# Eight rooms in place of four for raw gate and up weights in a fused attention and feed-forward kernel

## The chip, the cores and the metric

The kernel runs on the 8 cores of one Trainium2 chip. Each core takes one batch item (256 rows of 1024) and all weights; the cores exchange nothing, and each reads the whole weight stream from memory for itself. A time is that of the slowest core, in device microseconds (us). Engines: PE is TensorE, DVE VectorE, ACT ScalarE, POOL GpSimd, SP SyncE, which here only issues DMAs.

## What is computed

```python
x = x + jnp.tanh(g_xattn[0]) * autocorrelation(_layernorm(x), ctx, ctx)
x = x + jnp.tanh(g_ffn[0]) * ffn(_layernorm(x))

def autocorrelation(Q, K, V):            # 8 heads of 128 columns, L = 256
    corr = ifft(fft(q) * conj(fft(k))).real
    w, idx = top_k(corr, 11); w = softmax(w)
    out = sum_i w_i * v[min(idx_i + pos, L - 1)]

def ffn(x):                              # D = 1024, I = 2752
    x = x * rsqrt(mean(x * x) + EPS) * rmsnorm_weight
    q, s = _quant_act(x)                 # s = max|x| / 127 per token, q = round(x / s)
    Wgq, wsg = _quant_w(Wg)              # the same per row of the weights
    Wuq, wsu = _quant_w(Wu)
    gate = (q @ Wgq.T) * s * wsg.T
    up = (q @ Wuq.T) * s * wsu.T
    q2, s2 = _quant_act(silu(gate) * up)
    Wdq, wsd = _quant_w(Wd)
    return (q2 @ Wdq.T) * s2 * wsd.T
```

The weights arrive as float32 and are quantised on the chip, row by row, in every execution.

## The kernel before

**Units.** The weights come in 30 units. Units 0 to 20 hold 128 rows of the gate and the same 128 of the up matrix (1024 KB), unit 21 the last 64 of each (512 KB), units 22 to 29 are down units 0 to 7, 128 rows of 2752 (1376 KB). Each passes through five engines:

- SP loads the raw float32 rows (`load`, L418 to 427). Gate and up units go to four rooms of 2048 columns in the tile `raw`, unit u to room u % 4. Down units 0 and 4 go to a room of their own (`U_room`), the others to thirds of `raw`.
- DVE takes the largest absolute value of each row (`largest_rows`, L751), then scale and inverse (L768, L774).
- POOL multiplies and rounds in place (L497; for down units the first 1792 columns, L501, and ACT the rest, L600).
- PE transposes the rounded rows, in tiles of up to 8 blocks of 128, into one of four slots (L1113, L1120). A gate and up unit has two tiles, a down unit three.
- ACT copies a slot to `wT` or `wdT` as bf16 (L574), and PE multiplies: `gate_up` (L1235, 16 matmuls a unit), `down` (L1265).

**When a room is free.** `raw_before(u)` gives the number of tiles that PE must have transposed before unit u may be loaded: all of the last unit whose room overlaps. So unit 12 waits for unit 8, and so on. SP handles everything in one order, and an item that waits holds all behind it: units 0 to 4, the swaps of the second half's keys (`swap_keys`) and of the held spectra of half 0 (`swap_held`), units 5 to 8, `swap_held(1)`, the norm weights `w_rms` (L473), units 9 to 20, down unit 0 (22), 21, 23 to 29. The norm weights go to the room of `R` of the top-k search and wait for its last masked sum (`mask_done`).

**The first part (to about 100 us)** is the attention, in two halves of four heads: DFTs as matmuls, products on DVE, inverse DFT, DVE's search for the 11 largest, softmax, the spectra of the weights, and `aggregate(h, t)` for half h and rows t (L1168 to L1185). Among these steps the engines' programs have units 0 to 11 written in by hand. PE's order near the end is: units 5 and 6, the weight spectra of half 1, `aggregate(0, 1)`, unit 7, `aggregate(1, 0)`, `aggregate(1, 1)`, units 8 to 11. Then follow the second norm and the quantised tokens.

**The gate and up stage (about 104 to 170 us).** DVE does units 12 to 15, and then for each pair p of units its product `gate(p)` (L965, waits for PE's banks of units 2p and 2p + 1), followed by units up to `SCALED[p]` (unit 16 after pair 0, 17 and 18 after pair 1, 19 after 2, 20 and 21 after 3, down unit 0 after 4, and so on) and, after pairs 4 and 8, a maximum over a group of eight hidden blocks (L992). ACT applies silu (L705) and the up scale (L709), rounds its part of a down unit (L600) and copies slots. PE alternates `gate_up(i)` with transposes up to `TRANSPOSED_BY`. After the last pair DVE takes the maximum over all (L1012), scales and rounds the hidden values (L1036, L1041), and PE runs the down projection.

**Memory.** The tile `region` (24 x 1024 columns) is used twice: in the attention it holds the context `ck` (columns 0 to 2D), the spectra `KS` (2D to 6D) and `US` (6D to 10D), `PT` (10D), `S1_0` (12D), the folds (14D to 16D) and more; in the second part the hidden values, the transposed down weights and the tokens.

```python
SCALED = [17, 19, 20, 22, 23, 24, 25, 26, 26, 26, 26]
TRANSPOSED_BY = [14, 16, 18, 20, 21, 22, 23, 23, 23, 23, 24]
```

Of the kernel before, what the change touches and what calls it, by code (L numbers as in the profile page):

```python
# [16 lines left out]
P = 128  # L17
B, L, D, I = 8, 2 * P, 1024, 2752
# [18 lines left out]


UNITS = NI + NK
GU_SLOTS, WD_SLOTS = 4, 3  # L40
WD_RING = WD_SLOTS + 1
WD_SPLIT = 14 * P
LAST_SPLIT = 7 * P
# [105 lines left out]
def transposed_before(u, n):  # L149

    return TRANSPOSED.index((u, n))
# [22 lines left out]
def program(nc, io, out):  # L174
    ctx = ExitStack()
    with ctx:
# [63 lines left out]
        CR = heads(part(D))  # L240
        R_room = part(D)
        R = heads(R_room)
        w_rms = R_room
        W = heads(part(D))
        WT = halves(part(D))
        ODD = heads(part(HALF))
# [5 lines left out]
        hid, group_max = hid_room[:, 0:NI, :], hid_room[:, NI:, :]  # L252
        q2 = part(NI * L // 2).bitcast(BF16).rearrange("p (n l) -> p n l", n=NI)
        wdT = [part(NI * P // 2).bitcast(BF16).rearrange("p (n d) -> p n d", n=NI) for _ in range(WDT_SLOTS)]

        U_room = part(max(NT * D, I))
        U = U_room[:, 0:NT * D].rearrange("p (t d) -> p t d", t=NT)
# [109 lines left out]

        def raw_gu(u):

            at, n = (u % GU_SLOTS) * 2 * D, 2 if u < NI - 1 else 1  # L370
            return raw[:, at:at + n * D].rearrange("p (g d) -> p g d", g=n)

        def raw_wd(j):
            if j % WD_RING == 0:
                return U_room[:, 0:I]
            at = (WD_SLOTS - j % WD_RING) * I
            return raw[:, at:at + I]

        def raw_range(u):
            if u < NI:  # L380
                at = (u % GU_SLOTS) * 2 * D
                return at, at + (2 * D if u < NI - 1 else D)
            at = (WD_SLOTS - ((u - NI) % WD_RING or -1)) * I
            return at, at + I

        def raw_before(u):

            a0, a1 = raw_range(u)
            if u == NI:
                return TRANSPOSED.index(("q", NT - 1)) + 1  # L390
            over = [v for v in range(u) if raw_range(v)[0] < a1 and a0 < raw_range(v)[1]]
            return transposed_before(over[-1], len(tiles_of(over[-1])) - 1) + 1 if over else 0

        def full(eng, *name):

# [19 lines left out]
        @block.sync  # L415
        def _(sp):
            def load(u):
                if raw_before(u):  # L418

                    sp.wait_ge(slot_full, raw_before(u))  # L420
                if u < NI - 1:
                    sp.dma_start(raw_gu(u), io["wgu"][u]).then_inc(gu_in[u % GU_SLOTS], 16)
                elif u == NI - 1:
                    sp.dma_start(raw_gu(u)[:, 0, :], io["wgu_last"]).then_inc(gu_in[u % GU_SLOTS], 16)
                else:
                    j = u - NI
                    sp.dma_start(raw_wd(j), wd_d[j]).then_inc(wd_in[j % WD_RING], 16)

            def swap_keys():

                for i in range(2):
                    wait_emptied(sp, "k", 1, i)
                for to in (0, 64):
                    sp.dma_start(KS[1][to:to + 64, 1], KS[1][64 - to:P - to, 0]).then_inc(k_swapped, 16)

            def swap_held(h):

                for i in range(2):
                    wait_emptied(sp, "u", h, i)
                last = ck[P - 1:P, 1, h * HALF:(h + 1) * HALF]  # L440
                for dst, src in ((US[h][64:P, 1], US[h][0:64, 0]), (US[h][1:64, 1], US[h][65:P, 0]),
                                 (US[h][0:1, 1, 1], US[h][64:65, 0, 1]),

                                 (US[h][0:1, 1, 0], last)):
                    sp.dma_start(dst, src).then_inc(u_swapped[h], 16)

            for h in range(2):
                c = slice(h * HALF, (h + 1) * HALF)
                sp.dma_start(ck[:, :, c], c_d[:, :, c]).then_inc(ctx_in[h], 16)
                if h == 0:  # L450
                    sp.dma_start(const[:, 0:C_FWDS], io["const"][:, 0:C_FWDS]).then_inc(fwd_in, 16)
                    for t in range(NT):
                        for half in range(2):
                            d = slice(half * HALF, (half + 1) * HALF)
                            sp.dma_start(xl[:, t, d], x_d[:, t, d]).then_inc(x_in[t][half], 16)
                    sp.dma_start(const[:, C_FWDS:C_FWDU], io["const"][:, C_FWDS:C_FWDU]).then_inc(fwds_in, 16)
                    load(0)
                    load(1)
                    for first, end in ((C_IDENT, C_END), (C_FWDU, C_AGG)):
                        sp.dma_start(const[:, first:end], io["const"][:, first:end]).then_inc(const_in, 16)  # L460
            for n, name in enumerate(("g_x", "g_f")):
                sp.dma_start(gates[:, n:n + 1], io[name].partition_broadcast(P)).then_inc(gate_in, 16)
            for u in range(2, RMS_LOAD):
                if u == GU_SLOTS:
                    sp.dma_start(const[:, C_AGG:C_IDENT], io["const"][:, C_AGG:C_IDENT]).then_inc(agg_in, 16)
                load(u)
                if u == GU_SLOTS:
                    swap_keys()
                    swap_held(0)
            swap_held(1)  # L470

            sp.wait_ge(mask_done, 2 * HEADS)
            sp.dma_start(w_rms, io["w_rms"].partition_broadcast(P)).then_inc(rms_in, 16)  # L473
            for u in [*range(RMS_LOAD, DOWN_LOAD), NI, *range(DOWN_LOAD, NI), *range(NI + 1, UNITS)]:
                load(u)
                if u == NI + 3:

                    sp.wait_ge(row_scale_done, NI)
                    sp.dma_start(wsu_last[0:LAST, :], ws[LAST:P, NI - 1, 0:1]).then_inc(wsu_in, 16)
            tiles = [(j, 0, NT) for j in range(NK - 1)] + [(NK - 1, t, t + 1) for t in range(NT)]  # L480
            for n, (j, t0, t1) in enumerate(tiles):
                sp.wait_ge(out_done, n + 1)
                c = slice(j * P, (j + 1) * P)
                sp.dma_start(out_d[:, t0:t1, c], xl[:, t0:t1, c]).then_inc(result_out, 16)
            sp.wait_ge(result_out, 16 * len(tiles))

        @block.gpsimd
        def _(pool):
# [61 lines left out]
            pool.wait_ge(mean_sq_eps_done, 1)  # L550
            pool.tensor_tensor(r2, ms2, minus_half[:, :], ALU.pow).then_inc(rms_root_done, 1)
            for p in range(NI // 2 - 1):
                weights(SCALED[p - 1] if p else Q_AFTER + GU_SLOTS)
                for i in (2 * p, 2 * p + 1):

                    wait_emptied(pool, "gu", i)
                    pool.wait_ge(silu_done, i + 1)
                    pool.tensor_tensor(hid[:, i, :], hid[:, i, :], gs[p % 2][:, i % 2, :], ALU.mult).then_inc(hidden_done, 1)  # L558
# [10 lines left out]
        def _(act):  # L569
# [44 lines left out]
            def keys(h):  # L614
# [3 lines left out]
                if h == 0:  # L618
                    for i in range(2):
                        empty(KS[h][:, 1, i, :], "ks", h, i)  # L620

            def held(h):

                for i in range(2):
                    empty(US[h][:, 0, i, :], "u", h, i)
# [36 lines left out]
            weights(1)  # L662
            odd(0)
            keys(1)
            held(0)
            exponents(0)
            weights(2)
# [65 lines left out]
        def _(dve):  # L733
# [7 lines left out]
            def largest_rows(u):  # L741

                if u < NI:
                    dve.wait_ge(gu_in[u % GU_SLOTS], 16 * (u // GU_SLOTS + 1))
                    src = raw_gu(u)
                else:
                    j = u - NI
                    dve.wait_ge(wd_in[j % WD_RING], 16 * (j // WD_RING + 1))
                    src = raw_wd(j)
                n = 2 if u < NI - 1 else 1  # L750
                dve.tensor_reduce(am[:, u, 0:n], src, AX_X, ALU.max, apply_absolute_value=True).then_inc(row_max_done, 1)  # L751
# [169 lines left out]
            def normalised(t):  # L921

                dve.wait_ge(stats2_done, NT + t + 1)
                dve.bn_aggr(mv2[:, t, :], bn[:, 1, t, :, :]).then_inc(mean2_done, 1)
                dve.wait_ge(mean2_done, t + 1)
                dve.tensor_scalar(veps2[:, t:t + 1], mv2[:, t, 1:2], LN_EPS, None, ALU.add).then_inc(var2_done, 1)
                dve.scalar_tensor_tensor(out=U[:, t, :], in0=xl[:, t, :], scalar=mv2[:, t, 0:1], in1=w_rms[:, :],
                                         op0=ALU.subtract, op1=ALU.mult).then_inc(centred_done, 1)

            def largest_token(t):  # L930
# [20 lines left out]
            dve.tensor_tensor(sc, a, rs, ALU.mult).then_inc(round_scale_done, 1)  # L951
            dve.tensor_scalar(s_127, s, 1.0 / QMAX, None, ALU.mult).then_inc(scale_127_done, 1)

            weights(Q_AFTER + GU_SLOTS)

            def gate(p):

# [366 lines left out]
```

## Time and profile before

| What | Value |
|---|---|
| median of the 2 runs shown | 218.73 us (217.44 to 220.02) |
| the profiled execution, its own time | 215.48 us |
| its span, slowest core (3) | 213.2 us |
| spans of the eight cores | 208.9 to 213.2 us |
| mean granted TensorE clock of the cores | 0.919 to 0.943 |
| busy on core 3 | DVE 172.0, PE 166.1, ACT 115.6, POOL 106.1 us |
| moved by DMA on core 3 | 40.34 MB |

Rows of the trace are those of one execution on its slowest core. Times in them count from the start of the span; the execution's own time is 2.3 us longer than the span. The bracket at the end of a timeline row is the time that the engine sat idle before the instruction, and what ended the wait. PEclk is the granted clock as a share of full speed.

### The profile page before, as it was taken

To read this page: it belongs to the slowest core of one execution; us is meant where nothing else is said; L and a number is where in the kernel's file an instruction comes from. 1 tells how busy PE (TensorE), PEld (TensorE's weight loads), DVE (VectorE), ACT (ScalarE), POOL (GpSimd) and SP (SyncE) were. 2 spreads that over 40 slices of the span, in tenths; PEclk is the share of its full clock that TensorE was granted. 3 is DMA by queue.
4 is the path that set the end of the run, shared out by engine and by line. 5 is a ranking of instruction groups with operands and counts; after the bars stand their busy time and mean duration, and the time that the engine had idled before them with its cause. 6 is when DMAs were issued, how large, how long until landed. Compare 5 with 4: busy or idle time off the path is not lost.

```text
span 213.2 us, 3700 instructions; the slowest of 8 cores (208.9 to 213.2 us)
## 1 busy us (share of the span) xinstructions
PE 166.1 (78%) x1426; PEld 120.7 (57%) x1426; DVE 172.0 (81%) x272; ACT 115.6 (54%) x175; POOL 106.1 (50%) x97
## 2 busy tenths in 40 slices
PE   0273884969869799993399978992999568799994
PEld 0111842535724545462289966892788356688874
DVE  0486819999999986998999687499889889999643
ACT  2033170784406593039594989265996754069760
POOL 0011694008888099973189888572754200056600
PEclk9999696787969999999589999999699979999999
DMA  7899887490562394208987999929730249501131
GB/s 117 269 253 328 272 223 189 127 361 31 197 236 62 83 377 131 101 0 283 275 301 275 307 290 302 337 73 355 248 160 0 66 198 315 220 0 29 32 96 49
DMA packets 9473, 40.34 MB, mean 189 GB/s; under 512 B 1394, under 2 KB 3826, under 8 KB 5744
## 3 DMA queue, kind: packets, MB, share of 16 engines
q1 hardware_dynamic: 9456, 40.11, 58.6%
q8 instruction: 11, 0.18, 0.3%
q14 instruction: 6, 0.05, 0.1%
HBM read 37.49 MB, written 1.05 MB: 181 GB/s over the span
## 4 chain that ended last, share of the span: by engine, by line
DVE 45%; PE 22%; DMA 14%; issue 6%; ACT 5%; SPq 5%; POOL 2%; DVEq 0%; ACTq 0%
DVE am L751 14%; DMA raw<-in_wgu 9%; PE work L1265 8%; PE work L1235 6%; DMA raw<-in_wgu_last 5%; PE slots L1120 3%; DVE region L1036 3%; DVE ws L768 3%; DVE region L992 2%; DVE region L1041 2%; PE work L1168 2%; PE work L1184 2%; DVE region L834 1%; DVE am L757 1%; DVE M L829 1%
## 5 line engine op out<-in xcount | busy, mean ns | idle before, releaser
L751 DVE TENSOR_REDUCE am<-raw 128x2 f32<-128x2048 f32 (+2 forms) x28 | 67.0, 2395 | 11.9 <-DMA raw<-in_wgu 8.4
L497 POOL TENSOR_SCALAR raw<-raw,rw 128x1024 f32<-128x1024 f32 x43 | 47.5, 1120 | 37.0 <-DVE rw L774 37.0
L574 ACT ACTIVATE wT<-slots 128x1024 bf16<-128x1024 f16 x43 | 41.0, 1038 | 13.8 <-PE slots L1113 13.8
L1235 PE MATMUL work<-region,wT 128*128 128x256 bf16 (+1 forms) x352 | 41.6, 278 | 0.0
L1235 PEld LDWEIGHTS work<-region,wT 128*128 128x128 bf16 (+1 forms) x352 | 34.7, 100 | 4.5 <-issue 0.2
L1113 PE MATMUL slots<-ident,raw 128*128 128x128 f16 x344 | 23.9, 221 | 7.0 <-ACT ident L659 4.0
L1127 PE MATMUL work<-region,const 128*128 128x512 f32 x28 | 17.6, 768 | 14.5 <-DVE region L791 9.5
L1113 PEld LDWEIGHTS slots<-ident,raw 128*128 128x128 f16 x344 | 20.9, 99 | 13.6 <-DMA const<-in_const 4.8
L574 ACT ACTIVATE region<-slots 128x1024 bf16<-128x1024 f16 (+1 forms) x26 | 23.0, 954 | 5.6 <-PE slots L1120 5.4
L1265 PE MATMUL work<-region 128*128 128x128 bf16 (+1 forms) x352 | 24.1, 220 | 2.5 <-DVE region L1041 2.4
L1265 PEld LDWEIGHTS work<-region 128*128 128x128 bf16 (+1 forms) x352 | 20.3, 97 | 5.9 <-DVE region L1041 3.3
L612 ACT ACTIVATE region<-work 128x512 f32<-128x512 f32 x18 | 10.4, 596 | 22.2 <-PE work L1127 18.9
L705 ACT ACTIVATE region<-region,ws 128x256 f32<-128x256 f32 (+1 forms) x22 | 11.2, 510 | 15.6 <-DVE region L965 14.6
L1127 PEld LDWEIGHTS work<-region,const 128*128 128x128 f32 x28 | 6.1, 239 | 23.1 <-issue 14.7
L558 POOL TENSOR_TENSOR region<-region 128x256 f32<-128x256 f32 x20 | 14.4, 730 | 9.3 <-ACT region L709 9.2
L501 POOL TENSOR_SCALAR raw<-raw,rw 128x1792 f32<-128x1792 f32 (+1 forms) x6 | 10.8, 1801 | 7.5 <-DVE rw L774 7.5
L501 POOL TENSOR_SCALAR region<-region,rw 128x1792 f32<-128x1792 f32 x2 | 3.5, 1760 | 21.7 <-DVE rw L774 21.7
L1177 PE MATMUL work<-region,const 128*128 128x512 f32 x16 | 9.0, 714 | 2.8 <-DVEq L867 2.8
L768 DVE TENSOR_SCALAR ws<-am 128x2 f32<-128x2 f32 (+1 forms) x30 | 9.6, 319 | 1.0
L1120 PE MATMUL slots<-ident,raw 128*128 128x128 f16 (+1 forms) x132 | 10.1, 234 | 0.0
L528 POOL TENSOR_TENSOR region<-region 128x1024 f32<-128x1024 f32 x4 | 9.3, 2352 | 1.5 <-DVE region L864 1.5
L1120 PEld LDWEIGHTS slots<-ident,raw 128*128 128x128 f16 (+1 forms) x132 | 8.9, 106 | 2.0 <-issue 1.2
(111 smaller groups left out, 238.8 us busy)
## 6 DMA issues: line engine op xcount, KB each, us to landing
raw<-in_wgu SPq DMA_DIRECT2D x21, 1024.0 KB, 8.7
raw<-in_wd SPq DMA_DIRECT2D x6, 1376.0 KB, 7.9
region<-in_wd SPq DMA_DIRECT2D x2, 1376.0 KB, 10.4
region<-in_ctx SPq DMA_DIRECT2D x2, 512.0 KB, 11.4
xl<-in_x SPq DMA_DIRECT2D x4, 256.0 KB, 7.9
region<-region SPq DMA_DIRECT2D x4, 256.0 KB, 6.6
out<-xl SPq DMA_DIRECT2D x7, 128.0 KB, 1.8
region<-in_w_rms SPq DMA_DIRECT2D x1, 512.0 KB, 5.7
```

The costliest lines, as they stand in the source:

```text
L497: pool.tensor_scalar(raw_gu(u)[:, g, :], raw_gu(u)[:, g, :], rw[:, u, g:g + 1], LOW_MAGIC, ALU.mult, ALU.add).then_inc(rounded_by_pool, 1)
L501: pool.tensor_scalar(t, t, rw[:, u, 0:1], LOW_MAGIC, ALU.mult, ALU.add).then_inc(rounded_by_pool, 1)
L558: pool.tensor_tensor(hid[:, i, :], hid[:, i, :], gs[p % 2][:, i % 2, :], ALU.mult).then_inc(hidden_done, 1)
L574: act.activation(out_ap, src, ACT.Copy, bias=-HALF_MAGIC).then_inc(slot_free, 1)
L705: act.activation(t, t, ACT.Silu, scale=ws[0:n, i, 0:1]).then_inc(silu_done, 1)
L751: dve.tensor_reduce(am[:, u, 0:n], src, AX_X, ALU.max, apply_absolute_value=True).then_inc(row_max_done, 1)
L768: dve.tensor_scalar(ws[:, u:end, 0:n], am[:, u:end, 0:n], 1.0 / QMAX, 1e-8, ALU.mult, ALU.max).then_inc(row_scale_done, end - u)
L1113: mm = pe.transpose(dst[:, blk - b0, :], low(src), ident16[:, :])
L1120: mm = pe.transpose(dst[0:r, blk - b0, :], low(raw_wd(u - NI)[:, blk * P:blk * P + r]), ident16[:, :])
L1127: filled(pe.matmul(use(name, h, i), table(first, i), src[:, i, :], start=True, stop=True), name, h, i)
L1235: mm = pe.matmul(bank[0:n, g * L:(g + 1) * L], w, qT[:, k, :], start=(k == 0), stop=(k == NK - 1))
L1265: mm = pe.matmul(work[:, b, t * P:(t + 1) * P], q2[0:n, i, t * P:(t + 1) * P], wdT[j % WDT_SLOTS][0:n, i, :], start=(i == 0), stop=(i == N ...
```

## The change

It does four things.

- Gate and up units have eight rooms. `SLOT_OF` lists them: units 0 to 11 use rooms 0 to 3 as before, units 12 to 15 rooms 4 to 7, units 16 to 19 rooms 0 to 3, units 20 and 21 rooms 4 and 5. Rooms 4 to 7 lie in `region`, columns 8D to 16D, in the places of `S1_0` (room 4), the folds (5), `US[1]` (6) and `PT` (7). The first load into room 4 waits for the bank of `aggregate(0, 1)` to be full, that into rooms 5 to 7 for `aggregate(1, 1)`. A later load into a room waits for the transposes of the last unit in it. Unit 12 no longer waits for unit 8, nor 13 to 15 for 9 to 11.
- The norm weights are loaded into the first half of `ck` and wait for the four swaps of `swap_held(1)` to have landed, not for `mask_done`.
- The two DMAs of `swap_keys` are issued from ACT's queue, right after `keys(1)`, and no longer from SP's.
- Down units 1, 2, 3 (and 5, 6, 7) take the thirds of `raw` in rising order, where they took them in falling order.

```diff
-GU_SLOTS, WD_SLOTS = 4, 3
+WD_SLOTS = 3
+SLOT_OF = [0, 1, 2, 3, 0, 1, 2, 3, 0, 1, 2, 3, 4, 5, 6, 7, 0, 1, 2, 3, 4, 5]
+GU_SLOTS = 8
...
-        w_rms = R_room
+        w_rms = ck[:, 0, :]
...
+        more_raw = region[:, 4 * 2 * D:8 * 2 * D]
...
         def raw_gu(u):
-            at, n = (u % GU_SLOTS) * 2 * D, 2 if u < NI - 1 else 1
-            return raw[:, at:at + n * D].rearrange("p (g d) -> p g d", g=n)
+            at, n = (SLOT_OF[u] if SLOT_OF[u] < 4 else (SLOT_OF[u] + 2) % 4) * 2 * D, 2 if u < NI - 1 else 1
+            room = raw if SLOT_OF[u] < 4 else more_raw
+            return room[:, at:at + n * D].rearrange("p (g d) -> p g d", g=n)
...
-            at = (WD_SLOTS - j % WD_RING) * I
+            at = (j % WD_RING - 1) * I
...
-            over = [v for v in range(u) if raw_range(v)[0] < a1 and a0 < raw_range(v)[1]]
+            if u < NI:
+                over = [v for v in range(u) if SLOT_OF[v] == SLOT_OF[u]]
+            else:
+                over = [v for v in range(u) if (v >= NI or SLOT_OF[v] < 4) and raw_range(v)[0] < a1 and a0 < raw_range(v)[1]]
...
+        def loads_before(u):
+            return sum(1 for v in range(u) if SLOT_OF[v] == SLOT_OF[u])
...
                 if raw_before(u):
                     sp.wait_ge(slot_full, raw_before(u))
+                if u < NI and SLOT_OF[u] >= 4 and not loads_before(u):
+                    full(sp, "agg", min(SLOT_OF[u] - 4, 1), 1)
...
             for u in range(2, RMS_LOAD):
-                if u == GU_SLOTS:
+                if u == 4:
                     sp.dma_start(const[:, C_AGG:C_IDENT], io["const"][:, C_AGG:C_IDENT]).then_inc(agg_in, 16)
                 load(u)
-                if u == GU_SLOTS:
-                    swap_keys()
+                if u == 4:
                     swap_held(0)
             swap_held(1)
-            sp.wait_ge(mask_done, 2 * HEADS)
+            sp.wait_ge(u_swapped[1], 64)
             sp.dma_start(w_rms, io["w_rms"].partition_broadcast(P)).then_inc(rms_in, 16)
...
             weights(1)
             odd(0)
             keys(1)
+            swap_keys()
             held(0)
...
-                    dve.wait_ge(gu_in[u % GU_SLOTS], 16 * (u // GU_SLOTS + 1))
+                    dve.wait_ge(gu_in[SLOT_OF[u]], 16 * (loads_before(u) + 1))
```

What each engine computes, and in which order, is the same on DVE, POOL, PE and ACT.

## Rows read from the trace of the kernel before

**Rows 1.** The page: busy time of all engines, and two lines of the 40 slices of 5.33 us

```profile
PE 166.1 (78%) x1426; PEld 120.7 (57%) x1426; DVE 172.0 (81%) x272; ACT 115.6 (54%) x175; POOL 106.1 (50%) x97
...
PEclk9999696787969999999589999999699979999999
...
DMA  7899887490562394208987999929730249501131
```

**Rows 2.** Windows on core 3: busy us of each engine (instructions), TensorE clock, DMA share, GB/s

```profile
109.00:119.30 10.30, 10.30 (x123) 9.53 (x121) 8.78 (x12) 7.48 (x11) 9.55 (x10) 1.00 0.77 259
119.30:136.60 17.30, 15.21 (x171) 13.13 (x169) 12.00 (x14) 14.49 (x23) 13.75 (x15) 1.00 1.00 300
```

**Rows 3.** Timeline of VectorE: start us, length us, instruction, wait before it and its releaser

```profile
119.25 2.29 DVE L751 TENSOR_REDUCE am<-raw 128x2 f32<-128x2048 f32 x1 [0.37 <-DMA raw<-in_wgu]
...
130.32 0.69 DVE L965 TENSOR_TENSOR region<-work,region 128x512 f32<-128x512 f32 x1 [0.99 <-PE work L1235]
...
130.92 2.28 DVE L751 TENSOR_REDUCE am<-raw 128x2 f32<-128x2048 f32 x1
...
136.63 1.22 DVE L751 TENSOR_REDUCE am<-raw 128x1 f32<-128x1024 f32 x1 [2.70 <-DMA raw<-in_wgu_last]
...
145.72 0.68 DVE L965 TENSOR_TENSOR region<-work,region 128x512 f32<-128x512 f32 x1
...
155.10 0.69 DVE L965 TENSOR_TENSOR region<-work,region 128x512 f32<-128x512 f32 x1 [1.44 <-PE work L1235]
```

**Rows 4.** Timeline of SyncE's queue, its DMA issues

```profile
30.89 1.17 SPq L434 DMA_DIRECT2D region<-region  x2
...
58.12 3.00 SPq L445 DMA_DIRECT2D region<-region  x4
...
70.03 0.34 SPq L473 DMA_DIRECT2D region<-in_w_rms  x1
...
82.32 0.33 SPq L422 DMA_DIRECT2D raw<-in_wgu  x1
...
94.43 4.36 SPq L422 DMA_DIRECT2D raw<-in_wgu  x4
...
109.35 4.71 SPq L422 DMA_DIRECT2D raw<-in_wgu  x2
```

**Rows 5.** Timeline of TensorE

```profile
80.38 1.02 PE L1185 MATMUL work<-region,const 128*128 128x512 f32 x2
...
92.49 1.02 PE L1185 MATMUL work<-region,const 128*128 128x512 f32 x2
...
132.23 3.66 PE L1235 MATMUL work<-region,wT 128*128 128x256 bf16 x32
...
149.10 1.08 PE L1120 MATMUL slots<-ident,region 128*128 128x128 f16 x8 [3.90 <-ACT region L600]
...
150.11 15.49 PE L1235 MATMUL work<-region,wT 128*128 128x256 bf16 x128
```

**Rows 6.** Timelines of GpSimd, of ScalarE and of VectorE in the attention

```profile
125.51 2.21 POOL L497 TENSOR_SCALAR raw<-raw,rw 128x1024 f32<-128x1024 f32 x2 [0.99 <-DVE rw L774]
...
37.26 0.60 ACT L612 ACTIVATE region<-work 128x512 f32<-128x512 f32 x1 [5.60 <-PE work L1127]
...
147.96 1.09 ACT L600 ACTIVATE region<-region,rw 128x960 f32<-128x960 f32 x1
...
43.01 2.35 DVE L809 TENSOR_TENSOR region<-work,region 128x1024 f32<-128x1024 f32 x2
```

**Rows 7.** Windows on core 3, columns as in rows 2

```profile
44.00:47.00 3.00, 1.18 (x9) 0.98 (x9) 2.76 (x3) 2.45 (x6) 0.00 (x0) 0.97 0.99 404
...
66.00:68.00 2.00, 2.00 (x6) 0.91 (x5) 1.89 (x10) 2.00 (x5) 2.00 (x3) 1.00 0.06 13
...
71.00:74.00 3.00, 1.77 (x12) 1.21 (x11) 2.95 (x3) 2.04 (x5) 0.00 (x0) 1.00 0.43 108
```

**Rows 8.** The page: DMA issues, KB each, median us from issue to landing

```profile
region<-region SPq DMA_DIRECT2D x4, 256.0 KB, 6.6
```

More of the change, by code:

```diff
@@ L380, in raw_range @@
             if u < NI:
-                at = (u % GU_SLOTS) * 2 * D
+                at = SLOT_OF[u] * 2 * D
                 return at, at + (2 * D if u < NI - 1 else D)
-            at = (WD_SLOTS - ((u - NI) % WD_RING or -1)) * I
+            at = ((u - NI) % WD_RING - 1) * I
             return at, at + I
@@ L420, in load @@
                     sp.wait_ge(slot_full, raw_before(u))
+                if u < NI and SLOT_OF[u] >= 4 and not loads_before(u):
+                    full(sp, "agg", min(SLOT_OF[u] - 4, 1), 1)
                 if u < NI - 1:
-                    sp.dma_start(raw_gu(u), io["wgu"][u]).then_inc(gu_in[u % GU_SLOTS], 16)
+                    sp.dma_start(raw_gu(u), io["wgu"][u]).then_inc(gu_in[SLOT_OF[u]], 16)
                 elif u == NI - 1:
-                    sp.dma_start(raw_gu(u)[:, 0, :], io["wgu_last"]).then_inc(gu_in[u % GU_SLOTS], 16)
+                    sp.dma_start(raw_gu(u)[:, 0, :], io["wgu_last"]).then_inc(gu_in[SLOT_OF[u]], 16)
                 else:
@@ L427, in load @@
                     sp.dma_start(raw_wd(j), wd_d[j]).then_inc(wd_in[j % WD_RING], 16)
[L429 to L434, printed above, removed]
             def swap_held(h):
@@ L552, in _ @@
             for p in range(NI // 2 - 1):
-                weights(SCALED[p - 1] if p else Q_AFTER + GU_SLOTS)
+                weights(SCALED[p - 1] if p else Q_AFTER + 4)
                 for i in (2 * p, 2 * p + 1):
@@ L620, in keys, with swap_keys @@
                         empty(KS[h][:, 1, i, :], "ks", h, i)
+            def swap_keys():
+                for i in range(2):
+                    wait_emptied(act, "k", 1, i)
+                for to in (0, 64):
+                    act.dma_start(KS[1][to:to + 64, 1], KS[1][64 - to:P - to, 0]).then_inc(k_swapped, 16)
             def held(h):
@@ L926, in normalised @@
                 dve.tensor_scalar(veps2[:, t:t + 1], mv2[:, t, 1:2], LN_EPS, None, ALU.add).then_inc(var2_done, 1)
-                dve.scalar_tensor_tensor(out=U[:, t, :], in0=xl[:, t, :], scalar=mv2[:, t, 0:1], in1=w_rms[:, :],
+                dve.scalar_tensor_tensor(out=U[:, t, :], in0=xl[:, t, :], scalar=mv2[:, t, 0:1], in1=w_rms,
                                          op0=ALU.subtract, op1=ALU.mult).then_inc(centred_done, 1)
@@ L952, in _ @@
             dve.tensor_scalar(s_127, s, 1.0 / QMAX, None, ALU.mult).then_inc(scale_127_done, 1)
-            weights(Q_AFTER + GU_SLOTS)
+            weights(Q_AFTER + 4)
             def gate(p):
```

## The prediction

> **What bounds the kernel now.** I read the page first. DVE is busy 172.0 of 213.2 us and PE 166.1, so neither is full, and the line of the slices for DMA is uneven [rows 1]: 8 to 9 tenths busy from about 96 to 138 us, and 4, 2 and 0 in the three slices before (80 to 96). That pattern says that weights come late in one stretch while the engines have spare time in another. The windows [rows 2] size it: 259 GB/s in 109.0 to 119.3, 300 (share 1.00) in 119.3 to 136.6. VectorE's timeline, read unit by unit, then shows who pays [rows 3]: DVE waits for the landing of four units, 17 first (0.37 us at 119.25), then 18 and 19, and 21 last (2.70 at 136.63), 4.43 us in all. In between it waits for PE (0.99 before pair 3 at 130.32, 1.44 before pair 7 at 155.10), so that these 4.43 us can't simply be taken off: I have to carry them through the stage. The chain that ended last runs through the landing of unit 21, then DVE (unit 21, pair 4, unit 22, the first group maximum, pair 5 at 145.72), then ScalarE's rounding of down unit 0, then PE's second tile of it and eight units of matmuls in a row [rows 3, 5, 6].
>
> **Why the weights are late.** SyncE's queue issues unit 11 at 82.32, then nothing until 94.43, because unit 12 goes into the room of unit 8, and PE transposes units 8 to 11 only after the last aggregate [rows 4, 5]. 12 to 15 go out from 94.43 to 98.8 (the four of that row), and 16 at 109.35, since unit 12 must be transposed first. From there each load leaves one at a time, and the stream never catches up.
>
> **The change, part by part.**
> *Loads.* Unit 12 now waits for the aggregate of half 0, rows 128 to 255, whose last matmul ends at 80.38 + 1.02 = 81.4 [rows 5]; it stands behind unit 11 (82.32 [rows 4]) and leaves at 82.7, 11.7 us sooner, into the slices that show 2 and 0. Units 13, 14, 15 wait for the last aggregate, 92.49 + 1.02 = 93.5 [rows 5]; 16 to 19 follow when 8 to 11 are transposed, 94.4 to 98.5, the very times at which 12 to 15 left before [rows 4]. So seven units, 7 x 1.049 = 7.34 MB, are queued by 98.5. Then 20 (behind unit 12's transposes, 109.35 [rows 4]), down unit 0 (1.41 MB) and 21 (0.52 MB; behind unit 13's transposes, 113.7, where unit 17 left before, the second of its row) keep the queue fed. A load's first bytes come some 1.6 us after its issue (94.43 issued, nothing in the slice that ends at 95.9 [rows 1, 4]). At the 300 GB/s of the full stretch [rows 2] unit 13 lands at 95.1 + 3.5 = 98.6, unit 17 at 112.6, 19 at 119.6, 20 at 123, down unit 0 at 128, 21 at 95.1 + 10.32/0.300 = 129.5. Against 119.25 and 136.63 for 17 and 21 [rows 3], they come about 7 us sooner. DVE wants 21 at about 133, so the waits go, with 3.5 us to spare.
>
> *What is late next: DVE and PE handing over.* I follow the stage with durations that don't change. A unit costs DVE 2.28 + 0.17 + 0.17 and gaps, 2.60 from start to start. Unit 17 starts 0.4 sooner, at 118.8 (ahead of it stands pair 1, held by PE), 18 at 121.4, and pair 2 at 124.0, 1.4 sooner. Unit 19 ends at 127.2. Pair 3 needs PE's unit 7. GpSimd rounded unit 18 from 125.51, having waited 0.99 for DVE [rows 6]; now it can start at 124.5, as soon as it is done with unit 17, and PE's tiles of unit 18 end 0.6 sooner. Pair 3 starts at 129.7 (before 130.32), so here PE gives back only 0.6. Unit 20 starts at 130.4, and 21 at 133.3 without its 2.70, 3.4 sooner. Pair 4 follows at 134.8, and PE's units 8 and 9, which started at 132.23 [rows 5] and start now at 131.0 (unit 19's rounding 1.2 sooner), are just done (134.6). From unit 21 to pair 5 DVE had no wait, 9.09 us for them, pair 4, unit 22 and the group maximum [rows 3]; that length stays, so pair 5 starts at 142.4, not 145.72: 3.3 sooner. ScalarE's rounding of down unit 0 follows it by 2.24 (147.96 [rows 6]), and PE's second tile then starts at 145.8, not 149.10.
>
> *The clock.* Before, PE had waited 3.90 us for that tile [rows 5], and the slice behind it grants 6 tenths (the 28th after the first [rows 1]), so for part of it the 1.2 GHz level in place of 2.4, and eight units, 128 matmuls, took 15.49; 32 matmuls at the full level take 3.49 from start to start (3.66 with the modelled end [rows 5]), which makes 14.0. PE's work ahead of that tile ends now at about 144.2, so it waits only 1.6. The rows speak both ways on such a gap: PE was busy 1.18 us of 44 to 47 and the slices there grant 8 and 7 tenths; it was busy 1.77 us of 71 to 74 and the next slices grant full speed [rows 1, 7]. Mine lies between them; PE has been busy without a long gap ahead of it, so I take it that the clock holds, barely likelier than not: a further 1.4 on PE. DVE then needn't wait the 1.44 at pair 7, which starts at 150.6 in place of 155.10: 4.5 sooner. DVE is the bound from there (PE ends its last unit at 161, DVE asks for it at 162.3), and all that follows, the last group, the rounding and the down projection, keeps its order and its lengths. Sum: 4.5 us; 3.3 if the clock drops all the same; never under the 1.2 that PE's units 8 and 9 gain if DVE's part is lost.
>
> *The norm weights* go to the room of the context's first half once the held swaps of half 1 have landed. SyncE issued these by 58.12 + 3.00 [rows 4], and the DMA engines moved 13 GB/s in 66 to 68 [rows 7], so they are in by about 67. The load leaves then, not at 70.03. Nobody waited for it. Unit 9 (70.42) hangs on unit 5's transposes at 70.1 anyway. Gain 0, cost 0; the cost begins only if the swaps land after 76, since DVE takes unit 9 at 83 and a load took 5.5 us with a short queue (unit 17, issued at 113.7, read at 119.25 [rows 3, 4]).
>
> *Second key swap on ScalarE's queue.* Two issues, 1.17 us on SyncE [rows 4], stand now after ScalarE's keys at 30.9. ScalarE then sat idle 5.60 us up to 37.26, held by PE [rows 6], which covers them; without that cover they cost 1.2. The waits in front are for ScalarE's own instructions. Behind them in its queue stand the copies of the held spectra: the first comes 1.1 later, but the second, which SyncE's next swaps need, ends at 37.9 as before. DVE reads the swapped keys in the second product of the row at 43.01 [rows 6], 12 us after the issue; such a swap took 6.6 to land in the median [rows 8]. Bounds: 0 to 1.2, taken 0. SyncE's queue loses an item that nobody behind it felt, since the held swaps wait till 37.9.
>
> *Down units* 1 to 3 go to raw's three thirds in the other order, so they wait for units 17, 18 and 19 in place of 19, 21 and 21: sooner. DVE never waited for them. Nothing.
>
> **Sum.** The profiled execution took 215.48 us with a span of 213.2; less 4.5 it is 211.0. The median of the two runs shown is 218.73, 1.5% above it, so the forecast in that measure is 214.2, minus 2.1%.
>
> **Rivals.**
> 1. *The drop of the clock stays, or ScalarE is late with its rounding.* Then PE still needs 15.49 for the eight units, and the gain stops at 3.3: 215.4. For: the stretch at 44 to 47 had a drop behind it, and my own 1.6 is a difference of two estimates. Against: the stretch at 71 to 74 had none.
> 2. *PE's order paces the stage.* The transposes of 19 to 21 stand between matmuls, and DVE, early, finds PE not ready at every pair. Only the 1.2 us come through: 217.5. For: PE is busy 10.30 of 10.30 us in 109.0 to 119.3 [rows 2], and DVE waited for it at three pairs. Against: PE idled 3.90 at 149.1 because of DVE.
> 3. *Memory, not rooms, sets the arrival.* The eight cores read the same stream; with seven units queued each gets less. The same 10.32 MB then need a rate of 10.32/(136.63 - 95.1) = 249 GB/s or less to bring unit 21 no sooner: 218.7, no change. Against: 300 GB/s held for 17 us with three loads queued.
> 4. *Slower: the queued loads share the engines and land together.* With seven loads in flight, unit 13 lands late though it left first. Fully shared, all are in at 95.1 + 24.5 = 119.6; DVE wants 13 at 106.2 and waits 13.4, less the 4.5 gained: 227.6. It turns slower than before if unit 13 lands after 110.7, 17 us from its issue. Against: unit 20 was in by 130.92 (DVE read it with no wait [rows 3]) though down unit 0 and 21 were queued behind it within 4 us: loads land in order here.
> The Trainium skill, DMA: Bandwidth & Descriptors, section "Two DMAs through the same engine are not ordered", says that descriptors of a queue start in order but may finish otherwise, and that nothing orders transfers across the 16 engines. By that rule rival 4 is possible; the row of unit 20 shows it small here.
>
> **How the numbers follow.** Forecast 0.45, its own range 213.0 to 215.6; rival 1 0.28; rival 2 0.11; rival 3 0.06; rival 4 0.05; 0.05 is left for a gain above 6 us or what I don't see. The two runs shown lie 1.2% apart and the profiled one lies below both, so the range is 211.6 to 218.0. Two per cent, about what a measurement of this kernel can tell from no change, is 214.4, which cuts the forecast's own range in half: faster by over 2% 0.36 (0.25 from the forecast, 0.07 from rival 1, 0.04 from the rest), within 2% 0.59, slower 0.05.
>
> **What would show it.** Right: unit 12 issued near 82.7 and 13 to 19 within 93.5 to 99; no DVE idle for gate and up loads behind unit 12; pair 5 3 us sooner against the last aggregate; PE's wait ahead of down unit 0's second tile under 2.5 us and no slice under 9 there; an unchanged length from the last group maximum to the end. Wrong: DVE waiting for unit 13 or 14 (rival 4), waits of DVE for PE of over 4 us in the stage (rival 2), a rate under 260 GB/s from 96 to 125 (rival 3), the load of unit 9 held by the swaps.

## The result, and the profile after

The changed kernel takes 212.66 us (median of 11 executions, 208.72 to 216.26) against 217.31 for the kernel before (10 executions, 214.67 to 220.31); the ratio is 0.972 with a 95% interval of 0.962 to 0.981. A second timing of the same two kernels gave 0.966 (0.957 to 0.975). In some executions the cores of one die, or of both, run at a granted clock near 0.83 in place of 0.90 to 0.95 and end later: ratios rest on the faster executions of each kernel (so 0.972 isn't 212.66/217.31, which is 0.979), the stretches below leave such cores out, and in the second timing all 17 executions of the kernel before had such cores while the two of the changed kernel behind the ratio had none, so that 0.966 is no measure of the change. The profiled execution took 209.16 us, with a span of 207.3 on core 4.

The page of the changed kernel, busy time of the engines and two lines of the 40 slices (5.18 us each):

```profile
PE 162.3 (78%) x1426; PEld 120.3 (58%) x1426; DVE 172.2 (83%) x272; ACT 115.3 (56%) x175; POOL 106.1 (51%) x97
...
PEclk9998599969999789999759999999999969999999
DMA  6899996680594930907999999980700709501121
```

DVE's busy time is what it was [rows 1]; the span is shorter by idle time. The 6 that PEclk had behind 149 us is gone, and the DMA line has a 9 in the slice from 83 to 88, where it had a 2.

Windows of core 4 (busy us of each engine, TensorE clock, DMA share, GB/s):

```profile
82.30:93.00 10.70, 10.70 (x37) 4.98 (x36) 10.31 (x12) 0.53 (x2) 10.38 (x9) 1.00 0.51 196
95.00:109.00 14.00, 7.33 (x68) 5.92 (x69) 12.84 (x23) 11.90 (x15) 6.37 (x7) 0.76 1.00 304
109.00:119.30 10.30, 10.30 (x120) 9.51 (x119) 8.88 (x12) 7.65 (x13) 8.68 (x9) 1.00 1.00 307
```

The third row answers to the 259 GB/s of [rows 2], where the DMA share was 0.77: the stream has no gap there any more. SyncE's issues on the same core:

```profile
81.65 0.43 SPq L439 DMA_DIRECT2D region<-in_wgu  x1
...
93.83 3.93 SPq L439 DMA_DIRECT2D raw<-in_wgu  x4
108.15 0.33 SPq L439 DMA_DIRECT2D region<-in_wgu  x1
...
112.53 0.33 SPq L441 DMA_DIRECT2D region<-in_wgu_last  x1
```

Unit 12 leaves at 81.65; units 16 to 19 are issued by 97.8. The view of the last gate and up load alone gives its time to landing:

```profile
DMA to landing us min/median/max: 15.6/15.6/15.6
```

So unit 21 is in at 112.5 + 15.6 = 128.1 on this core, where DVE starts unit 12 1.46 us sooner than on core 3 in the trace before (102.11 against 103.57); on that scale it is 129.6. VectorE's timeline of core 4 shows what DVE makes of it:

```profile
117.00 0.69 DVE L982 TENSOR_TENSOR region<-work,region 128x512 f32<-128x512 f32 x1 [1.21 <-PE work L1252]
...
128.25 0.69 DVE L982 TENSOR_TENSOR region<-work,region 128x512 f32<-128x512 f32 x1 [1.78 <-PE work L1252]
...
131.66 1.20 DVE L768 TENSOR_REDUCE am<-region 128x1 f32<-128x1024 f32 x1
133.46 0.69 DVE L982 TENSOR_TENSOR region<-work,region 128x512 f32<-128x512 f32 x1 [0.21 <-PE work L1252]
...
140.99 0.68 DVE L982 TENSOR_TENSOR region<-work,region 128x512 f32<-128x512 f32 x1
...
148.87 0.69 DVE L982 TENSOR_TENSOR region<-work,region 128x512 f32<-128x512 f32 x1
```

The rows are pairs 1, 3, unit 21, pairs 4, 5 and 7 [rows 3]. No load is waited for; over all eight cores DVE's waits for weights behind 100 us were 3.6 to 5.6 us before and are 0.0 on each core now. Pair 7 doesn't wait for PE either. TensorE's timeline, the second tile of down unit 0 and the matmuls behind it [rows 5]:

```profile
144.37 0.74 PE L1137 MATMUL slots<-ident,region 128*128 128x128 f16 x8 [1.35 <-ACT region L609]
145.05 14.26 PE L1252 MATMUL work<-region,wT 128*128 128x256 bf16 x128
```

A wait of 1.35 in place of 3.90 us, and 14.26 in place of 15.49 for the same 128 matmuls.

The gain by stage, from the starts of these instructions in VectorE's timelines, as means of the eight cores of each profile:

| Stretch (us) | before | after | difference |
|---|---|---|---|
| pair 0 to pair 3 | 16.40 | 15.82 | -0.58 |
| pair 3 to pair 5 | 15.47 | 12.77 | -2.70 |
| pair 5 to pair 7 | 9.38 | 7.88 | -1.50 |
| pair 7 to the last maximum (L1012, now L1029) | 14.59 | 14.60 | 0.01 |
| all of the stage | 55.84 | 51.08 | -4.76 |
| last maximum to DVE's last addition | 41.73 | 41.83 | 0.10 |
| start to DVE's read of unit 2 | 27.77 | 26.38 | -1.39 |
| unit 2 to the last mask of half 1 | 39.16 | 39.03 | -0.13 |

The row on unit 2 needs an explanation, since no edit touches the loads of units 0 to 3.

### The profile page after: what moved, and what is told of

Its sections match the earlier page's. It is cut to its first block, busy times and chain, and to the rows that moved or that the text cites. A ratio compares the mean times of both kernels' runs of the same rounds, so it can differ in the third digit from the quotient of the medians.

```text
span 207.3 us, 3700 instructions; the slowest of 8 cores (202.8 to 207.3 us)
## 1 busy us (share of the span) xinstructions
PE 162.3 (78%) x1426; PEld 120.3 (58%) x1426; DVE 172.2 (83%) x272; ACT 115.3 (56%) x175; POOL 106.1 (51%) x97
## 4 chain that ended last, share of the span: by engine, by line
DVE 45%; PE 27%; DMA 8%; ACT 5%; issue 5%; SPq 5%; POOL 3%; DVEq 0%
DVE am L768 14%; PE work L1252 8%; PE work L1282 8%; DMA raw<-in_wgu 8%; PE slots L1137 3%; DVE region L1053 3%; DVE ws L785 3%; PE work L1185 2%; DVE region L1009 2%; DVE region L1058 2%; PE work L1201 2%; SPq L466 2%; DVE region L851 2%; DVE am L774 1%; ACT wT L583 1%
## 5 line engine op out<-in xcount | busy, mean ns | idle before, releaser
L768 DVE TENSOR_REDUCE am<-raw 128x2 f32<-128x2048 f32 (+1 forms) x22 | 54.4, 2474 | 2.6 <-DMA raw<-in_wgu 1.8
L506 POOL TENSOR_SCALAR raw<-raw,rw 128x1024 f32<-128x1024 f32 x32 | 35.3, 1118 | 23.8 <-DVE rw L791 23.8
L1252 PE MATMUL work<-region,wT 128*128 128x256 bf16 (+1 forms) x352 | 40.3, 273 | 0.0
L1144 PE MATMUL work<-region,const 128*128 128x512 f32 x28 | 15.5, 689 | 14.0 <-DMA const<-in_const 9.9
L1130 PEld LDWEIGHTS slots<-ident,raw 128*128 128x128 f16 x256 | 15.8, 101 | 9.0 <-issue 3.1
L1130 PE MATMUL slots<-ident,raw 128*128 128x128 f16 x256 | 17.7, 225 | 3.5 <-ACT ident L675 1.7
L1144 PEld LDWEIGHTS work<-region,const 128*128 128x128 f32 x28 | 5.3, 209 | 21.3 <-DMA const<-in_const 11.2
L768 DVE TENSOR_REDUCE am<-region 128x2 f32<-128x2048 f32 (+2 forms) x7 | 15.6, 2223 | 0.0
L506 POOL TENSOR_SCALAR region<-region,rw 128x1024 f32<-128x1024 f32 x11 | 12.2, 1120 | 5.4 <-DVE rw L791 5.4
L785 DVE TENSOR_SCALAR ws<-am 128x2 f32<-128x2 f32 (+1 forms) x30 | 10.3, 342 | 1.0
```

The costliest lines, as they stand in the source:

```text
L506: pool.tensor_scalar(raw_gu(u)[:, g, :], raw_gu(u)[:, g, :], rw[:, u, g:g + 1], LOW_MAGIC, ALU.mult, ALU.add).then_inc(rounded_by_pool, 1)
L785: dve.tensor_scalar(ws[:, u:end, 0:n], am[:, u:end, 0:n], 1.0 / QMAX, 1e-8, ALU.mult, ALU.max).then_inc(row_scale_done, end - u)
L1130: mm = pe.transpose(dst[:, blk - b0, :], low(src), ident16[:, :])
L1144: filled(pe.matmul(use(name, h, i), table(first, i), src[:, i, :], start=True, stop=True), name, h, i)
L1252: mm = pe.matmul(bank[0:n, g * L:(g + 1) * L], w, qT[:, k, :], start=(k == 0), stop=(k == NK - 1))
```

## The experiments

Each kernel is the one before or the changed one with the edit shown. "Stage" is pair 0 to the last group maximum on cores of full clock: 55.8 before, 51.1 after. Ratios are to the kernel before on the same chip.

### The rooms alone

```diff
-        w_rms = ck[:, 0, :]
+        w_rms = R_room
...
-            sp.wait_ge(u_swapped[1], 64)
+            sp.wait_ge(mask_done, 2 * HEADS)
...
             keys(1)
-            swap_keys()
             held(0)
```

with the two swap DMAs back on SyncE's queue behind the load of unit 4.

> The changed kernel without its two other edits: the second key swap is back on SyncE's queue, the norm weights are back in their old room and wait for the masks. Theory A (the rooms are the whole change): pair 0 to the last group maximum, 55.8 us before and 51.1 after as a mean of the eight cores, is 51.1 +- 0.4 here, and the total is 4.5 to 6 us under the kernel before (ratio 0.972 to 0.980). Rival B (the earlier norm weights or the swap's queue carry part of it): that stretch is the same 51.1 but DVE reaches unit 2 at 27.8 and not 26.4, and the total lies over 1.2 us above the changed kernel.

Measured: ratio 0.978 (0.972 to 0.984), stage 51.0, 51.0, 51.4 and 51.4 on the four cores of full clock, unit 2 at 26.6. Neither the norm weights nor the key swap is needed for the stage's gain. The new order of the down units is still in this kernel, and no run takes it out; in the kernel before no core waited for a down unit in the stage, so it had no wait to save there. The interval overlaps that of the changed kernel, so the ratio alone can't say that nothing else counts; the stretches do.

### Each of the other edits alone, and the kernel before again

```diff
-                    swap_keys()
...
             keys(1)
+            swap_keys()
             held(0)
```

> The kernel before with one edit, the second key swap issued by ScalarE. Theory A: nothing, ratio 0.995 to 1.005, DVE reaches unit 2 at 26.4 to 27.8 as it happens. Rival B: the 1.4 us by which the changed kernel's unit 2 comes sooner (mean of the cores) are this edit's: unit 2 at 26.4 and a ratio near 0.993.

```diff
-        w_rms = R_room
+        w_rms = ck[:, 0, :]
...
-            sp.wait_ge(mask_done, 2 * HEADS)
+            sp.wait_ge(u_swapped[1], 64)
```

> The kernel before with one edit, the norm weights loaded into the first half of the context behind the held swaps. Theory A: nothing, ratio 0.995 to 1.005; the load leaves near 66 in place of 70, and unit 9 leaves no later than before. Rival B: the stretch from the last mask to the last weighted product of DVE, 7.8 us before and 7.5 after, shortens by 0.3.

> The kernel before, unchanged. Theory A: DVE's read of unit 2 (mean of the eight cores 27.8 us in the profile shown, 26.4 in that of the changed kernel) wanders by over 1 us from one execution to the next, so that the 1.4 us are no part of the change. Rival B: it stays within 0.4 us of 27.8. The ratio is 1.00 and shows how far such a measurement strays.

Measured: swap alone 1.005 (0.998 to 1.012), norm weights alone 1.001 (0.996 to 1.007): no effect that these intervals, some 0.7% wide to either side, can tell. The kernel before again had a median of 215.79 (4 executions) beside 216.40 (29). Unit 2 was read at 26.8, 27.6 and, in the unchanged kernel, at 25.7 us (means of eight cores), against the 27.8 of the profile shown first. It wanders by 2.0 us with no edit at all, so the 1.4 us of the table belong to no part of the change. From the last mask to DVE's last weighted product (L864) the norm weights' kernel took 7.84, not 7.5: rival B's 0.3 us is not there. ScalarE's two issues show on ScalarE's timeline of the changed kernel:

```profile
30.97 1.14 ACTq L636 DMA_DIRECT2D region<-region  x2
32.16 0.60 ACT L621 ACTIVATE region<-work 128x512 f32<-128x512 f32 x1 [1.27 <-issue]
33.98 0.60 ACT L621 ACTIVATE region<-work 128x512 f32<-128x512 f32 x1 [1.22 <-PE work L1144]
```

The copy behind them comes 1.27 us late, and the one that matters still waits for PE.

### Unit 12 late

```diff
-                    full(sp, "agg", min(SLOT_OF[u] - 4, 1), 1)
+                    full(sp, "agg", 1, 1)
```

> The changed kernel, but unit 12 too waits for the last aggregate, so it leaves at about 93.5 and not at 81.6. Theory A (bytes of the stream at 300 GB/s decide when unit 21 lands): everything behind unit 12 lands 3.5 us later than in the changed kernel, unit 21 near 132 to 133 where DVE asks for it 0 to 1.5 us sooner; pair 0 to the last group maximum is 51.1 to 52.3 us (mean of the cores; 51.1 in the changed kernel, 55.8 before). Rival B (the lead of unit 12 is what pays): the waits of before come back, 54 us or more.

### Five rooms

```diff
-SLOT_OF = [0, 1, 2, 3, 0, 1, 2, 3, 0, 1, 2, 3, 4, 5, 6, 7, 0, 1, 2, 3, 4, 5]
-GU_SLOTS = 8
+SLOT_OF = [0, 1, 2, 3, 0, 1, 2, 3, 0, 1, 2, 3, 4, 0, 1, 2, 3, 4, 0, 1, 2, 3]
+GU_SLOTS = 5
```

> The changed kernel with five rooms: unit 12 in the one in the region, after the aggregate of half 0, and 13 to 21 in turn in rooms 0 to 4 behind the transposes of the unit five before. Units 17 and later then leave one at a time, as before the change, but one unit sooner. Theory A: unit 12's lead of 3.5 us and one unit more of depth are enough, 51.1 to 52.3 us from pair 0 to the last group maximum. Rival B (depth of the queue is what pays): the stream has gaps again in 103 to 119, DVE waits over 2 us for units 17 to 21, and the stretch is 53.5 us or more.

Measured: with unit 12 late the stage took 51.19 (mean of eight cores), and only one core waited for unit 21, 0.28 us. The medians were 213.63 (4 executions) against 215.55 (11). The view of that load on core 4, issued at 111.1:

```profile
DMA to landing us min/median/max: 19.1/19.1/19.1
```

Here and in the changed kernel this load leaves behind unit 13's transposes, and here it takes 3.5 us longer to land (19.1 against 15.6): the bytes of one unit at 300 GB/s. Five rooms: stage 51.50 as a mean, 51.0 to 51.6 on seven cores, DVE's waits for weights 0 to 0.6 us; ratio 0.982 (0.976 to 0.988). The eighth core took 53.4; it comes back below. Both rivals fall. Neither the lead nor the depth is needed by itself: the eight rooms have slack, and five with one early unit are enough for nearly all of the gain.

### A longer wait of TensorE, and the clock

```diff
+        extra_done = sem("extra_done")
...
                 weights(SCALED[p])
+                if p == 4:
+                    dve.wait_ge(hidden_done, 8)
+                    dve.tensor_reduce(group_max[:, 1, :], hid[:, 0:8, :].rearrange("p n l -> p l n"), AX_X, ALU.max,
+                                      apply_absolute_value=True).then_inc(extra_done, 1)
+                    dve.wait_ge(extra_done, 1)
                 largest_of_group(p)
```

> The changed kernel with one more maximum over eight hidden blocks on DVE ahead of pair 5, 3.7 us of extra work whose result is not used, so that PE waits for down unit 0's second tile some 5 us in place of 1.35. Theory A (the clock falls behind a gap of near 4 us and not behind 1.35): the 128 matmuls behind the gap take 15.3 to 15.6 us in place of 14.26, DVE waits for PE at pair 7 again, and the last group maximum comes 4.6 to 5.2 us later than in the changed kernel. Rival B (the clock has no part): 14.3, and 3.7 us later.

Measured: TensorE's timeline of core 0, and two windows there:

```profile
145.84 1.17 PE L1143 MATMUL slots<-ident,region 128*128 128x128 f16 x8 [5.03 <-ACT region L610]
146.95 15.69 PE L1258 MATMUL work<-region,wT 128*128 128x256 bf16 x128
```

```profile
143.00:150.00 7.00, 4.16 (x23) 2.98 (x24) 6.93 (x6) 6.41 (x12) 4.59 (x5) 0.51 0.28 93
150.00:153.00 3.00, 3.00 (x30) 2.67 (x29) 1.19 (x5) 2.39 (x4) 1.78 (x1) 1.00 0.64 259
```

The granted clock is 0.51 in 143 to 150, the level of 1.2 GHz in place of 2.4, and 1.00 behind it. On cores 0, 1 and 4 to 7 pair 3 to pair 5 took 16.4 to 16.5 us (the 3.7 of the extra work), and pair 5 to pair 7 took 9.2 to 9.9 in place of 7.9, 1.3 to 2.0 us more than the work itself. The last group maximum came 4.9 to 6.0 us later against pair 0, and the ratio is 1.021 (1.013 to 1.029). Rival B, 3.7, falls. Theory A's mechanism holds, but its price was too low: on five of the six cores the maximum came later than its 4.6 to 5.2, and the 128 matmuls took up to 15.9 where it had at most 15.6.

Other runs have waits in between. Five rooms, TensorE on core 6 and on core 4, with a window of each:

```profile
143.33 0.74 PE L1137 MATMUL slots<-ident,region 128*128 128x128 f16 x8 [1.79 <-ACT region L609]
144.00 15.93 PE L1252 MATMUL work<-region,wT 128*128 128x256 bf16 x128
```

```profile
144.00:148.00 4.00, 4.00 (x23) 2.88 (x23) 3.82 (x4) 3.58 (x7) 3.15 (x4) 0.57 0.44 135
```

```profile
141.15 0.74 PE L1137 MATMUL slots<-ident,region 128*128 128x128 f16 x8 [1.61 <-ACT region L609]
```

```profile
144.00:148.00 4.00, 4.00 (x39) 3.58 (x38) 3.93 (x5) 4.00 (x7) 2.78 (x3) 1.00 0.90 290
```

A wait of 1.79 us was followed by 0.57, one of 1.61 by 1.00. But the kernel before again has, on core 3, a longer wait with no drop:

```profile
144.19 0.74 PE L1120 MATMUL slots<-ident,region 128*128 128x128 f16 x8 [2.84 <-ACT region L600]
144.87 14.27 PE L1235 MATMUL work<-region,wT 128*128 128x256 bf16 x128
```

There pair 7 didn't wait for PE and the stage took 54.7, where the other seven cores, with waits of 3.6 to 3.8 and a drop, took 55.2 to 57.0. So the length of the wait doesn't decide alone between 1.8 and 2.8 us. In the changed kernel (1.34 to 1.39 on all cores) and with unit 12 late (1.34 to 1.50) pair 5 to pair 7 was 7.9 on all sixteen. The 1.6 us of the prediction lay close to the one that was followed by a drop; the wait was 1.35.

### Filling VectorE's waits for TensorE

```diff
-SCALED = [17, 19, 20, 22, 23, 24, 25, 26, 26, 26, 26]
+SCALED = [18, 19, 21, 22, 23, 24, 25, 26, 26, 26, 26]
```

> The changed kernel with unit 17 ahead of pair 1 and unit 20 ahead of pair 3 on DVE (SCALED 18, 19, 21, 22 in place of 17, 19, 20, 22), which fills DVE's waits of 1.2 to 1.8 us for PE at pairs 1 and 3. Theory A (DVE is the bound from pair 4 on, PE has the slack): pair 5 and the last group maximum come 1.5 to 3 us sooner than in the changed kernel, ratio to the kernel before 0.960 to 0.970. Rival B (PE sets the pairs: a later pair 1 delays silu, GpSimd's rounding and so PE's transposes): within 1 us of the changed kernel or slower.

Measured: ratio 0.980 (0.974 to 0.985), no better than the changed kernel. VectorE's timeline of core 0 ahead of pair 4, and TensorE's ahead of down unit 0's second tile:

```profile
132.07 0.69 DVE L982 TENSOR_TENSOR region<-work,region 128x512 f32<-128x512 f32 x1 [3.06 <-PE work L1252]
```

```profile
143.02 0.74 PE L1137 MATMUL slots<-ident,region 128*128 128x128 f16 x8 [1.93 <-ACT region L609]
143.70 15.93 PE L1252 MATMUL work<-region,wT 128*128 128x256 bf16 x128
```

On most cores the waits at pairs 1 and 3 have become one of 3.06 at pair 4, and pair 0 to pair 5 takes 28.5 us where the changed kernel takes 28.6: up to there PE sets the pace, and theory A falls. TensorE's wait grew to 1.90 to 1.93 on all cores, and on five of them the clock fell (pair 5 to pair 7 9.4 to 9.5); on three it didn't (7.9). The stage was 52.5 to 52.6 and 51.0.

### Down unit 0 into that wait

```diff
-SCALED = [17, 19, 20, 22, 23, 24, 25, 26, 26, 26, 26]
+SCALED = [18, 19, 21, 23, 23, 24, 25, 26, 26, 26, 26]
```

> The changed kernel with units 16 and 17 ahead of pair 1, 18 ahead of pair 2, 19 and 20 ahead of pair 3, 21 and down unit 0 ahead of pair 4 (SCALED 18, 19, 21, 23, 23, 24, 25, 26). DVE waited 3.1 us for PE ahead of pair 4 when 17 and 20 were pulled forward; down unit 0 (3.35 us) fills that wait, and ScalarE rounds it one pair sooner. Theory A: PE finds down unit 0 ready and has no wait there (1.35 us before), pair 5 comes 2.5 to 3.3 us sooner against pair 0 than in the changed kernel, and PE becomes the bound: pair 0 to the last group maximum 48.5 to 49.7 us, ratio 0.965 to 0.972 where the changed kernel has 0.975 to 0.981. Rival B (memory: down unit 0 lands behind DVE's wish, near 128): DVE waits for it and the stretch is 50.5 us or more.

With down units 1 to 3 a pair sooner as well:

```diff
-SCALED = [17, 19, 20, 22, 23, 24, 25, 26, 26, 26, 26]
+SCALED = [18, 19, 21, 23, 24, 25, 26, 26, 26, 26, 26]
```

> As down0_early, but down units 1 to 3 too come one pair sooner on DVE (SCALED 18, 19, 21, 23, 24, 25, 26). Theory A: pairs 5 to 7 come as in the changed kernel or 0.3 sooner, since 3.35 us of unit 23 stand again ahead of pair 5; ScalarE's rounding of down unit 0 is early all the same, so PE has no wait there, and the DVE time is given back at pair 8, where no down unit is left: the stretch ends within 0.5 us of down0_early's. Rival B: down unit 1 isn't there yet (issued only behind unit 17's transposes) and DVE waits for it over 1 us.

The changed kernel unchanged, beside these two, and down unit 0 alone once more:

> The changed kernel, unchanged. Theory A (rooms: 4.9 us of the stage, nothing else; the rest of the first reading of 0.972 is chance): ratio to the kernel before 0.975 to 0.981, pair 0 to the last group maximum 51.1 us on undisturbed cores, PE's wait ahead of down unit 0's second tile 1.3 to 1.6 us with pair 5 to pair 7 at 7.9. Rival B (more of it is real): 0.972 or less.

> The kernel of down0_early once more, since its first timing had dies at a granted clock near 0.83 in every execution, and there PE, not DVE, sets the stage. Theory A: on cores at 0.92 and above pair 0 to the last group maximum is 48.8 to 49.8 us (51.0 in the changed kernel), and a timing with undisturbed executions gives 0.965 to 0.972. Rival B (the time saved in the stage is not a saving of the whole, since a slower core elsewhere sets the end): 0.975 or more.

Measured, the changed kernel again: stage 51.0 to 51.5 on its six cores of full clock, pair 5 to pair 7 at 7.9. The stretches are theory A's. The ratio, 0.966 (0.957 to 0.975), is rival B's, but it doesn't compare like with like, as said with the result. Two fairer figures of the same timing: the cores of full clock have spans in the ratio 204.9/210.2 = 0.975, and the medians of all executions are 216.33 and 218.02, 0.992. The second is small because a core near 0.83 then ends last, and on such cores the stage took 55.9 in the changed kernel, against 56.1 and 58.9 on the two of the swap alone. Stage and spans together speak for a gain of 4.8 to 5.4 us at full clock, and for less below it.

Down unit 0 alone, TensorE of core 1:

```profile
135.27 1.51 PE L1137 MATMUL slots<-ident,region 128*128 128x128 f16 x22
136.72 14.26 PE L1252 MATMUL work<-region,wT 128*128 128x256 bf16 x128
```

All 22 blocks go through at once and no clock is lost. Pair 3 to pair 5 takes 9.76 in place of 12.77, pair 7 waits 0.84 for PE on this core, and the stage takes 48.8 to 49.1 on the eight cores of full clock in two profiles: 2.2 us less than in the changed kernel, as theory A said. The whole didn't follow so well: the ratio is 0.984 (0.974 to 0.994) in the first timing, and the medians of the second, which has no ratio, are 215.37 and 218.01. The cores of full clock had mean spans of 210.2 (before, 61 readings), 204.9 (changed, 66) and 202.3 and 202.5 (down unit 0 early, 24 and 30), so on them it is the fastest. On cores at 0.83 its stage takes 55.6 where the changed kernel's takes 55.9, PE being the bound there, and such cores ended last in all 14 of its executions: that is rival B of the repeat. That it beats the changed kernel as a whole is not shown.

With down units 1 to 3 a pair sooner too, VectorE and TensorE of core 1 read:

```profile
150.95 3.72 DVE L1009 TENSOR_REDUCE region<-region 128x256 f32<-128x2048 f32 x1 [3.28 <-POOL region L567]
```

```profile
149.41 7.28 PE L1252 MATMUL work<-region,wT 128*128 128x256 bf16 x64 [2.52 <-ACT region L726]
```

The stage takes 52.0 to 53.1 (ratio 0.980, 0.973 to 0.988), longer than in the changed kernel: the unit that stood between pair 7 and pair 8 is gone, so DVE runs into the group maximum before GpSimd's products are there, and PE waits for its bank. Both my expectation and its rival missed that.

## Why the prediction was right and wrong

The measured time, 212.66, lies in the range and 1.5 under the forecast of 214.2. What went wrong is the size, and the weight that hung on it: the prediction put 0.59 on "within 2%" and 0.36 on "faster by over 2%", and the ratio's interval, 0.962 to 0.981, is all but wholly beyond 2%.

- *Why the weights are late, and that they come 7 us sooner.* Right. The issues came at 81.65, 92.5 to 97.8, 108.15 and 112.53, and unit 21 landed at 129.6 on core 3's scale, where 129.5 was worked out. One reading was off: the DMA line shows 7 to 9 tenths from 96 to 138 us, not 8 to 9, and its 7, at 112 to 117, lies in the stretch of 259 GB/s.
- *The hand-over of DVE and PE.* Right nearly to the tenth between the two profiles shown: pair 3 0.6 sooner (-0.58), pair 5 3.3 sooner (-3.28), PE's wait 1.6 expected and 1.35 found. The size up to pair 3 doesn't hold in other executions (see the sum).
- *The clock.* The mechanism was right and the sum had it (-1.2 at pair 7 expected, -1.50 found), but "barely likelier than not" was too timid: rival 1 got 0.28 and didn't come about on any of the changed kernel's 14 profiled cores of full clock. The late pair and core 6 of the five rooms show that it is real all the same. The two windows of [rows 7] couldn't settle that, and neither could the other cores of the profile before, whose waits at this place were 3.5 to 4.0 us, each with a drop behind it. That the wait came out at 1.35, on the safe side of 1.79, was in part luck.
- *"That length stays."* Right: the stretch behind pair 7 and that behind the stage changed by 0.0 and 0.1.
- *Norm weights, key swap, down units.* Gain and cost 0: the two that ran by themselves gave 1.001 and 1.005. The order of the down units was not run by itself.
- *The sum.* This is the step that failed. Its 4.5 us were sized on core 3 of one execution, and two of its terms are too small. "PE gives back only 0.6", at pair 3, holds in the profiles shown (16.40 to 15.82), but in the three others of the old loading (the kernel before again, the swap alone, the norm weights alone) that stretch took 17.15, 17.17 and 17.36 as means, and with eight rooms 15.8 to 15.9: 1.3 to 1.5 us. About half of the excess over 16.40 is waits for weights (2.0 to 2.2 us of them, 1.6 in the profile shown). The clock's term was 1.2 and is 1.50. The stage took 55.8, 56.0, 56.9 and 56.9 as means with the old loading and 51.1 to 51.2 with eight rooms, a gain of 4.8 to 5.8 and not 4.5, and the spans of the cores of full clock differ by 210.2 - 204.9 = 5.3. That is 2.5%, beyond the line at 2% at which the prediction cut its own range in half; one execution that happened to be mild put it on the line.
- *The frame.* The 218.73 was the median of two executions; that of ten is 217.31, which makes 1.4 of the 1.5 us between forecast and median. That the two medians then differ by 4.65, near the 4.5, is luck, since they mix cores of both clocks. What the ratio shows beyond 2.5% is not explained; some of it may be the first loads, which in the profile after came 1.4 us sooner for no reason of the change.
- *Rivals 2 to 4.* DVE's waits for PE in the stage were 3.1 us before and 3.2 after, under the 4 of the sign for rival 2. Memory gave 304 and 307 GB/s with the loads queued, not 249. DVE takes the loads in order and waited for none, so no disorder showed. The Trainium skill's rule in DMA: Bandwidth & Descriptors, "Two DMAs through the same engine are not ordered", was not seen to cost anything here, with up to seven loads of 1 MB queued.

## What to carry to other kernels

When a stream of loads is late at the end of a stage, look for where its queue stood idle before: one buffer that comes free sooner lets all behind it land sooner by its bytes over the rate of the full stream (3.5 us for 1 MB here), and that is worth something only as long as the consumer waits: past that point more rooms brought nothing here. Carry a saved wait forward through the hand-overs of the engines, pair by pair, and count what a shorter wait of TensorE gives back through its clock. Work a gain out on several executions, above all where the removed waits are waits for loads, and before setting the chances: DVE's work from pair 7 to the last maximum took 14.6 us on every core of full clock of both kernels, its waits for weights 3.1 to 6.5 in four profiles of the old loading. And ask which cores set the time: what is saved on DVE isn't saved where PE is the bound.

## What the runs showed of the hardware that I had not expected

- Ahead of down unit 0's second tile, behind nearly unbroken matmuls, waits of TensorE of 1.34 to 1.61 us were followed by full granted clock on every core of full mean clock, and waits of 3.2 to 5.1 by a drop on every one. In between it went both ways: one of 1.79 and one of 2.41 were followed by a drop, one of 2.84 wasn't, and of eight of 1.90 to 1.93 five were and three weren't. A drop cost 1.4 to 1.7 us in the rows shown (15.69 and 15.93 for 128 matmuls against 14.26), about as much as the shorter waits themselves.
- A filler that lengthened that wait from 1.35 to 1.93 us saved 0.1 us up to pair 5 and gave back 1.5 through the clock on five of eight cores.
- On cores with a granted clock near 0.83 PE is the bound of this stage: it took 55.9 with eight rooms and 55.6 with down unit 0 early, where at full clock the two differ by 2.2.
- The first megabytes of an execution land at times that wander by 2 us (unit 2 read at 25.7 to 27.8, means of eight cores) with the same program, which is over a third of what this change gains.
